# Feed-forward bias added on VectorE in PSUM, second normalisation on Pool

## The chip, the cores and the metric

The kernel runs on one core of one Trainium2 chip. The metric is the time of one execution on the device in microseconds (us). A core has a matrix engine (TensorE, PE in the profile; its weight loads are PEld), VectorE (DVE), ScalarE (ACT), Pool (POOL, GpSimd) and SyncE (SP), which only issues transfers. Each works through its own instructions in program order; semaphores hold them together. Matrix products land in PSUM, which TensorE, VectorE and ScalarE reach in this kernel; everything else lies in SBUF.

## What is computed

The reference is one transformer block with modulated layer norms over 32 sequences of 512 tokens and 256 channels. Cut to the half that matters here:

```python
h = _layernorm(x) * (1 + cb) + sb                      # modulated norm, per sequence
h = layer_norm(h, ln1_g, ln1_b)                        # a second norm on top
h = einsum('bsd,hd->bsh', h, ternary_quant(w1)) + b1   # up: 256 -> 1024
h = gelu(h)
h = layer_norm(h, ln2_g, ln2_b)
out = einsum('bsh,dh->bsd', h, ternary_quant(w2)) + b2 # down: 1024 -> 256
x = x + gb * out
```

Ahead of it stands attention with 16 heads (`x = x + ga * attention(...)`), which the change does not touch.

## The kernel before

The program has two phases, one after the other: attention over all 32 batches (one batch is one sequence), then the feed-forward phase, function `ffn_phase`. Only the second is changed.

A batch of 512 tokens is four tiles of 128 tokens. The loop over `b` has four steps `t` for each batch, and it is a software pipeline: in step (b, t) each engine works on several batches at once. The order of each engine's work is written out by hand in five loops, one for each engine, and all of them walk through the same (b, t).

TensorE, step (b, t): the four transposes of chunk 2t of batch b-1 (`transpose_u`, L1236; a chunk is 128 of the 1024 hidden columns); the up product of tile t of batch b (`up`, L1224 to L1228) into one of two PSUM buffers `up_ps`; the transposes of chunk 2t+1; in steps 0 and 2 the transposes of half of the normalised input of batch b+1 (`transpose_h`, L1212); the down product of tile t of batch b-2 (`down`, L1246 and L1247) into the only buffer `down_ps`. Each product is done twice, with the high and the low part of the activations (`h_hi` and `h_lo`, `u_hi` and `u_lo`). The ternary weights are exact. The bias enters the up product as one more product for each 512 columns: a matrix of ones times `bias1`, whose rows 0 and 1 hold the bias in two parts and whose other rows are zero (L1224).

ScalarE, step (b, t): `round_u` of chunk 2t (PSUM to `u_hi`, L1017); in steps 1 and 3 `round_h` (L1025); `square` of the tile before (L1033, sum of squares); `gelu` of tile t (L1041, from `up_ps`); `round_u` of chunk 2t+1; in steps 0 and 1 two tiles of `normalise_x` (L1048).

VectorE, step (b, t): `take_mean` (L1154) on the finished down product; `rest_of_u` of chunk 2t (L1148, the low part); `scale_and_gate` (L1164, which sets `down_ps` free and gives Pool its input); in steps 0 and 2 four `bn_stats` (L1108); in steps 1 and 3 `rest_of_h` (L1143); in step 3 `normalise_h` (L1137, the second normalisation, four tiles); small ones: `minus_mean_over_std` (L1130, tile `f_mmr`) in step 0, `variance_eps` (L1120), `variance_u` (L1125); `rest_of_u` of chunk 2t+1; last, in steps 0 and 2, four `bn_aggr` (L1114).

Pool, step (b, t): `add_out` (L954, adds the finished tile to the residual); in step 0 `add_constant` (L961 and the big L964, 128x1024); in step 1 `inverse_std` and `scale_x` (L971); in step 2 `shift_x` (L976); in step 3 two more inverse standard deviations.

The waits that matter for the change: `up` of tile t waits for `gelu` of tile t-2; `gelu` waits for `up`; `transpose_u` of chunk 0 waits for all four `gelu` of its batch, and of any chunk c for `rest_of_u` of chunk c-2; `rest_of_u` waits for `round_u`; `down` waits for `scale_and_gate` of the tile before; `transpose_h` waits for `normalise_h`; `normalise_x` waits for `minus_mean_over_std`.

Of the kernel before, what the change touches and what calls it, by code (L numbers as in the profile page):

```python
# [5 lines left out]
F32 = mybir.dt.float32  # L6
# [817 lines left out]
def ffn_phase(nc, io, keep, ctx):  # L824
# [7 lines left out]
    def sem(name):  # L832
# [28 lines left out]
    u_lo = [sb(f"f_ulo{i}", [P, KH, T], F32R) for i in range(2)]  # L861
    y = [sb(f"f_y{i}", [P, C]) for i in range(2)]
    tern1, tern2 = sb("tern1", [P, KC * HID], F32R), sb("tern2", [P, KH * C], F32R)
    b1_two, b1_s = sb("b1_two", [2, HID]), sb("b1_s", [2, HID])
    b1_hi, bias1 = sb("b1_hi", [2, HID], F32R), sb("bias1", [P, HID], F32R)
    ones = sb("ones", [P, P], F32R)
    minus_row1 = sb("minus_row1", [2, 1])
    ln1_g, ln1_b = sb("ln1_g", [P, KC]), sb("ln1_b", [P, KC])
    ln2_g, ln2_b, b2_all = sb("ln2_g", [P, KH]), sb("ln2_b", [P, KH]), sb("b2_all", [P, C])
    gain2 = sb("gain2", [P, KH])  # L870
    bias_l = sb("bias_l", [P, KC, 2])
    shift_l, gain_l = (u[0][:, i, :].rearrange("p (c j) -> p c j", j=P) for i in range(2))
    const_row, mean_row = sb("const_row", [P, C]), sb("mean_row", [P, C])
    up_ps = [pb(f"up_ps{i}", 2 * 512) for i in range(2)]
# [15 lines left out]
    xt_ok, hhi_ok, hlo_ok, up_ok, gelu_ok, usq_ok, urs_ok, ut_ok, uhi_ok, ulo_ok, down_ok, mean_ok, y_ok, out_ok = (  # L890
        sem("f_" + n) for n in ("xt", "hhi_ok", "hlo_ok", "up", "gelu", "usq_ok", "urs_ok", "ut", "uhi_ok", "ulo_ok",
                                "down", "mean_ok", "y_ok", "out_ok"))
    uve_ok, pow_ok = sem("f_uve_ok"), sem("f_pow_ok")
    const_in, tern_in, chain, factors_ok, const_ps_ok, const_ok = (
        sem("f_" + n) for n in ("const_in", "tern_in", "chain", "factors", "const_ps", "const"))

# [12 lines left out]
    with nc.Block() as block:  # L909
        @block.sync  # L910
        def _(sp):
            def small_constants():
                for a, n in ((ln1_g, "ln1_g"), (ln1_b, "ln1_b"), (ln2_g, "ln2_g"), (ln2_b, "ln2_b")):
                    sp.dma_start(a[:, :], io[n]).then_inc(const_in, 16)
                sp.dma_start(b1_two[:, :], io["b1"].partition_broadcast(2)).then_inc(const_in, 16)
                sp.dma_start(b2_all[:, :], io["b2"].partition_broadcast(P)).then_inc(const_in, 16)

            def ternary_weights():
                sp.dma_start(tern1[:, :].bitcast(F32), io["tern"][:, 0:KC * HID]).then_inc(tern_in, 16)
                sp.dma_start(tern2[:, :].bitcast(F32), io["tern"][:, KC * HID:]).then_inc(tern_in, 16)  # L920

            for b in BATCHES:
                n = b + 5
                if there(n):
                    wait(sp, xh_ok, n - 2)
                    sp.dma_start(x1[n % 3][:, :, :], x1_d[n]).then_inc(x1_in[n % 3], 16)
                n = b + 4
                if there(n):
                    wait(sp, h0_ok, n - 1)
                    sp.dma_start(shift_scale[n % 2][:, :, :],  # L930
                                 mod_rows[n, 3 * C:5 * C].rearrange("(a c) -> a c", a=2).partition_broadcast(P)).then_inc(ss_in[n % 2], 16)
                if b == -5:
                    small_constants()
                if b == -4:
                    ternary_weights()
                n = b - 3
                if there(n):
                    sp.wait_ge(out_ok, NT * (n + 1))
                    sp.dma_start(out_d[n], base[n % 3][:, :, :]).then_inc(out_left[n % 3], 16)
                n = b  # L940
                if there(n):
                    wait(sp, y_ok, NT * (n - 2))
                    sp.dma_start(gate[n % 3][:, :], mod_rows[n, 5 * C:6 * C].partition_broadcast(P)).then_inc(gate_in[n % 3], 16)
                    wait(sp, out_left[n % 3], 16 * (n // 3))
                    sp.dma_start(base[n % 3][:, :, :], x1_d[n]).then_inc(base_in[n % 3], 16)
            for i in range(3):
                sp.wait_ge(out_left[i], 16 * len(range(i, NB, 3)))

        @block.gpsimd
        def _(pool):  # L950
# [28 lines left out]
            def inverse_std(i, n):  # L979
                pool.wait_ge(ve_ok[i], n + 1)  # L980
                wait(pool, (xh_ok, h1_ok)[i], n)
                pool.tensor_tensor(rs[i][:, :], ve[i][:, :], half_pow[:, :], ALU.pow).then_inc(rs_ok[i], 1)

            def inverse_std_u(n):
                pool.wait_ge(uve_ok, n + 1)
                wait(pool, y_ok, NT * (n - 1))
                pool.tensor_tensor(urs[n % 2][:, :], uve[:, :], half_pow[:, :], ALU.pow).then_inc(urs_ok, 1)
# [3 lines left out]
            for b in BATCHES:  # L991
                for t in range(NT):
# [10 lines left out]
                        scale_x(b + 3)  # L1003
                    if t == 2 and there(b + 3):
                        shift_x(b + 3)
                    if t == 3 and there(b + 4):
                        inverse_std(0, b + 4)
                    if t == 3 and there(b - 1):
# [3 lines left out]
        def _(act):  # L1012
# [21 lines left out]
                               accum_out=usq[n % 2][:, t:t + 1]).then_inc(usq_ok, 1)  # L1034

            def gelu(n, t):
                act.wait_ge(up_ok, NT * n + t + 1)
                if t == 0:
                    wait(act, ut_ok, KH * (n - 1))
                    wait(act, y_ok, NT * (n - 3))  # L1040
                act.activation(u[n % 2][:, t, :], up_ps[t % 2][:, :], ACT.Gelu, scale=inv_scale[:, 0:1],  # L1041
                               accum_out=usum[n % 4][:, t:t + 1]).then_inc(gelu_ok, 1)
# [27 lines left out]
        def _(dve):  # L1070
# [9 lines left out]
            def factors():  # L1080
                dve.wait_ge(const_in, 16 * 6)
                link(dve.tensor_scalar(gain2[:, :], ln2_g[:, :], inv_scale[:, 1:2], HID ** 1.5, ALU.mult, ALU.mult))
                dve.tensor_copy(gain_l[:, :, :], gain2[:, :].unsqueeze(2).to_broadcast([P, KH, P]))
                dve.tensor_copy(bias_l[:, :, :], ln1_b[:, :].unsqueeze(2).to_broadcast([P, KC, 2]))
                dve.tensor_copy(shift_l[:, :, :], ln2_b[:, :].unsqueeze(2).to_broadcast([P, KH, P])).then_inc(factors_ok, 1)
                link(dve.tensor_scalar(ones[:, :], ident[:, :], 0.0, 1.0, ALU.mult, ALU.add))
                link(dve.tensor_scalar(minus_row1[:, :], ident[0:2, 1:2], -1.0, None, ALU.mult))

            def constants():
                dve.wait_ge(const_ps_ok, 1)  # L1090
                link(dve.scalar_tensor_tensor(out=b1_s[:, :], in0=b1_two[:, :], scalar=scale[0:2, 0:1],
                                              in1=up_ps[0][0:2, :], op0=ALU.mult, op1=ALU.add))
                link(dve.tensor_copy(b1_hi[:, :], b1_s[:, :]))
                link(dve.tensor_scalar(bias1[:, :], tern1[:, 0:HID].bitcast(F32), 0.0, None, ALU.mult))
                dve.scalar_tensor_tensor(out=bias1[0:2, :], in0=b1_hi[:, :].bitcast(F32), scalar=minus_row1[:, 0:1],
                                         in1=b1_s[:, :], op0=ALU.mult, op1=ALU.add)
                dve.scalar_tensor_tensor(out=const_row[:, :], in0=down_ps[:, 0:C], scalar=inv_scale[:, 1:2],
                                         in1=b2_all[:, :], op0=ALU.mult, op1=ALU.add)
                dve.tensor_scalar(mean_row[:, :], down_ps[:, C:2 * C], -1.0 / HID, None, ALU.mult).then_inc(const_ok, 1)
# [30 lines left out]
                dve.scalar_tensor_tensor(out=minus_mr[:, :], in0=mv[0][:, :, 0], scalar=-1.0, in1=rs[0][:, :],  # L1130
                                         op0=ALU.mult, op1=ALU.mult).then_inc(mmr_ok, 1)

            def normalise_h(n):
                dve.wait_ge(rs_ok[1], n + 1)
                wait(dve, xt_ok, KC * n)
                for t in range(NT):
                    ins = dve.tensor_scalar(h1[:, t, :], h0[n % 2][:, t, :], mv[1][:, t, 0:1], rs[1][:, t:t + 1],  # L1137
                                            ALU.subtract, ALU.mult)
                ins.then_inc(h1_ok, 1)

            def rest_of_h(n, k):
                dve.wait_ge(hhi_ok, KC * n + k + 1)
                dve.scalar_tensor_tensor(out=h_lo[n % 2][:, k, :], in0=xt_ps[:, :], scalar=ln1_g[:, k:k + 1],  # L1143
# [2 lines left out]
            def rest_of_u(n, c):  # L1146
                dve.wait_ge(uhi_ok, KH * n + c + 1)
                dve.scalar_tensor_tensor(out=u_lo[n % 2][:, c, :], in0=ut_ps[c % 2][:, :], scalar=gain2[:, c:c + 1],  # L1148
                                         in1=u_hi[n % 2][:, c, :].bitcast(F32), op0=ALU.mult, op1=ALU.subtract).then_inc(ulo_ok, 1)

            def take_mean(n, t):
                tile = NT * n + t
# [14 lines left out]
            for b in BATCHES:  # L1167
                for t in range(NT):
# [8 lines left out]
                        rest_of_u(b - 1, 2 * t)  # L1177
                    if there(n):
                        scale_and_gate(n, last)
                    if t == 0 and there(b + 2):  # L1180
                        dve.wait_ge(h0_ok, b + 3)
                        statistics(1, b + 2, h0[b % 2])
# [2 lines left out]
                        statistics(0, b + 4, x1[(b + 4) % 3])  # L1185
                    if t in (1, 3) and there(b + 1):
                        rest_of_h(b + 1, t // 2)
                    if t == 3 and there(b + 2):
                        normalise_h(b + 2)
                    if t == 3 and there(b + 4):  # L1190
                        variance_eps(0, b + 4)
                    if t == 0 and there(b + 3):
# [13 lines left out]
        def _(pe):  # L1206
# [8 lines left out]
            def up(n, t):  # L1215
# [5 lines left out]
                tok = slice(P * t, P * t + P)  # L1221
                for half in range(2):
                    out = up_ps[t % 2][:, 512 * half:512 * half + 512]
                    pe.matmul(out, ones[:, :], bias1[:, 512 * half:512 * half + 512], start=True, stop=False)  # L1224
                    for k in range(KC):
                        w = tern1[:, HID * k + 512 * half:HID * k + 512 * half + 512]
                        pe.matmul(out, h_lo[n % 2][:, k, tok], w, start=False, stop=False)  # L1227
                        ins = pe.matmul(out, h_hi[n % 2][:, k, tok], w, start=False, stop=(k == KC - 1))  # L1228
                ins.then_inc(up_ok, 1)

# [20 lines left out]
            pe.wait_ge(factors_ok, 1)  # L1251
            for half in range(2):
                for k in range(KC):
                    pe.matmul(up_ps[0][0:2, 512 * half:512 * half + 512], bias_l[:, k, :],  # L1254
                              tern1[:, HID * k + 512 * half:HID * k + 512 * half + 512].bitcast(F32),
                              start=(k == 0), stop=(k == KC - 1))
            for i, factor in enumerate((shift_l, gain_l)):
# [115 lines left out]
```

## Time and profile before

| | |
|---|---|
| median of 3 runs | 2566.52 us (2563.85 to 2566.69) |
| profiled execution | 2558.76 us, its span 2557.0 us |
| feed-forward phase in the span | about 1802 to 2557 us |
| TensorE busy, whole span | 2437.5 us (95%), mean granted clock 0.979 |
| VectorE / ScalarE / Pool busy | 1792.0 (70%) / 1513.6 (59%) / 856.4 us (33%) |

The span runs from the first to the last instruction of the profiled execution; the difference to its time lies around the span. Rows of a list in order of time give start, duration, engine, line, operation, output and inputs with their shapes, and in brackets the engine's idle time before it with what ended that. A row of several like instructions is marked x2, x4. The matrix products overlap in the records, so their price is the distance from start to start, or the piece that the chain of waits gives them. The granted clock is a share of the full 2.4 GHz.

### The profile page before, as it was taken

The numbers are of one execution on the slowest core, as the hardware profiler recorded it, in microseconds if no ns is written. First come the engines' busy times: TensorE is split into PE (matmuls) and PEld (weight loads), VectorE is DVE, ScalarE is ACT, GpSimd is POOL, SyncE is SP. The second block draws the span as 40 slices with busy tenths as digits, with TensorE's granted clock in tenths as the row PEclk, the third lists the DMA queues.
The fourth block names the chain that finished last, engine by engine and source line by source line (L and its number), as shares of the span: only waits on it lengthen the run. The fifth ranks groups of instructions, "written<-read, shape, count | busy, mean of one in ns | idle before, by whom it ended". The sixth has DMA issues, their size and how long they took to land. (4 is left out here: it accounts for less than half of the span.)

```text
span 2557.0 us, 60835 instructions
## 1 busy us (share of the span) xinstructions
PE 2437.5 (95%) x23622; PEld 1721.7 (67%) x23622; DVE 1792.0 (70%) x4281; ACT 1513.6 (59%) x2766; POOL 856.4 (33%) x949
## 2 busy tenths in 40 slices
PE   4999999999999999999999999999499999999997
PEld 2666666666666666666666666665379999999996
DVE  5677777777777777777777777775577777777764
ACT  1455555555555555555555555555288888888873
POOL 2122222122222222222123221222366666666643
PEclk7899999999999999999999999999699999999999
DMA  6323333333332333323334233331323333333211
GB/s 215 95 76 94 93 99 98 81 95 93 93 107 78 93 93 95 108 78 90 95 94 110 79 88 92 94 91 37 124 85 93 93 94 93 94 93 93 77 56 44
DMA packets 202834, 236.07 MB, mean 92 GB/s; under 512 B 38290, under 2 KB 146322, under 8 KB 202292
## 3 DMA queue, kind: packets, MB, share of 16 engines
q1 hardware_dynamic: 193348, 227.71, 31.9%
q0 software_dynamic: 9200, 4.47, 0.7%
q8 instruction: 189, 3.10, 0.5%
q14 instruction: 97, 0.79, 0.1%
HBM read 92.33 MB, written 35.85 MB: 50 GB/s over the span
## 5 line engine op out<-in xcount | busy, mean ns | idle before, releaser
L363 ACT ACTIVATE probs<-ex_bank 128x512 f32<-128x512 f32 x1280 | 742.0, 603 | 757.4 <-PE ex_bank L686 751.6
L643 PE MATMUL mx_bank<-k_st,q_st 63*128 63x256 f32 (+2 forms) x2048 | 716.4, 405 | 36.5 <-DVE row_max L533 12.0
L665 PE MATMUL ex_bank<-q_st,k_st 64*128 64x256 f32 (+2 forms) x2048 | 708.6, 403 | 0.8 <-ACT probs L363 0.6
L643 PEld LDWEIGHTS mx_bank<-k_st,q_st 63*128 63x128 f32 x2048 | 361.8, 187 | 243.3 <-issue 161.1
L528 DVE TENSOR_REDUCE row_max<-mx_bank 128x1 f32<-128x512 f32 x512 | 341.9, 684 | 187.2 <-PE mx_bank L686 186.8
L307 POOL DMA_DIRECT2D q_st<-neg_max x256 | 140.8, 553 | 901.5 <-PE ex_bank L686 834.9
L686 PE MATMUL mx_bank<-masks 64*128 64x64 bf16 (+1 forms) x3584 | 427.6, 200 | 0.0
L686 PE MATMUL ex_bank<-masks 64*128 64x64 bf16 (+1 forms) x3584 | 423.4, 199 | 0.0
L705 PE MATMUL pv_bank<-probs,v_ones 128*32 128x512 f32 (+3 forms) x4096 | 381.4, 445 | 0.1
L665 PEld LDWEIGHTS ex_bank<-q_st,k_st 64*128 64x128 f32 x2048 | 360.1, 186 | 7.4 <-ACT probs L363 3.2
L1148 DVE SCALAR_TENSOR_TENSOR f_ulo<-ut_ps,gain,f_uhi 128x512 fp32r<-128x512 f32 x256 | 192.3, 751 | 193.5 <-ACT f_uhi L1017 193.4
L530 DVE TENSOR_REDUCE row_max<-mx_bank 128x1 f32<-128x128 f32 x512 | 147.5, 288 | 218.0 <-PE mx_bank L686 217.7
L686 PEld LDWEIGHTS mx_bank<-masks 64*128 64x128 bf16 x3584 | 202.3, 96 | 116.2 <-issue 37.6
L531 DVE TENSOR_REDUCE row_max<-mx_bank 128x1 f32<-128x384 f32 x512 | 280.1, 547 | 0.0
L1246 PE MATMUL down_ps<-tern,f_ulo 128*128 128x256 f32 x1024 | 260.4, 292 | 10.9 <-DVE f_y L1164 10.9
L1247 PE MATMUL down_ps<-tern,f_uhi 128*128 128x256 f32 x1024 | 249.8, 282 | 0.0
L1017 ACT ACTIVATE f_uhi<-ut_ps,gain 128x512 fp32r<-128x512 f32 x256 | 174.9, 685 | 103.1 <-PE ut_ps L1236 102.5
L686 PEld LDWEIGHTS ex_bank<-masks 64*128 64x128 bf16 x3584 | 201.0, 95 | 40.5 <-issue 20.9
L1227 PE MATMUL up_ps<-tern,f_hlo 128*128 128x512 f32 x512 | 205.5, 401 | 0.0
L1228 PE MATMUL up_ps<-tern,f_hhi 128*128 128x512 f32 x512 | 203.6, 398 | 0.0
L1246 PEld LDWEIGHTS down_ps<-tern,f_ulo 128*128 128x128 f32 x1024 | 194.5, 190 | 12.6 <-DVE f_y L1164 9.4
L533 DVE TENSOR_REDUCE row_max<-mx_bank 128x2 f32<-128x512 f32 x256 | 169.6, 685 | 38.2 <-PE mx_bank L686 35.3
(156 smaller groups left out, 4906.9 us busy)
## 6 DMA issues: line engine op xcount, KB each, us to landing
q_st<-dense_q_hi SPq DMA_DIRECT2D x512, 64.0 KB, 2.1
k_st<-dense_k_hi SPq DMA_DIRECT2D x512, 64.0 KB, 2.1
x<-in_x SPq DMA_DIRECT2D x32, 512.0 KB, 5.0
q_st<-dense_q_lo SPq DMA_DIRECT2D x256, 64.0 KB, 2.1
k_st<-dense_k_lo SPq DMA_DIRECT2D x256, 64.0 KB, 2.1
res<-in_x SPq DMA_DIRECT2D x32, 512.0 KB, 4.3
x_rows<-res SPq DMA_DIRECT2D x32, 512.0 KB, 3.6
f_x<-x_rows SPq DMA_DIRECT2D x32, 512.0 KB, 3.8
```

What stands on the lines that cost most here:

```text
L363: act.activation(probs[g % 2][:, u, :], ex_bank[u % 2][:, :], ACT.Exp).then_inc(exp_ok, 1)
L528: ins = dve.reduce_max(out[:, v // 2, side, 3:4], bank[:, :], AX.X)
L531: ins = dve.reduce_max(out[:, v // 2, side, 2:3], bank[:, P:512], AX.X)
L643: pe.matmul(bank[:, at:at + keys], q_st[q][rows, pair, P * block_:P * block_ + P], k_st[q][rows, pair, 0:keys], start=(half == 0), stop=False)
L665: pe.matmul(bank[:, at:at + T - first], k_st[q][rows, pair, P * keys:P * keys + P], q_st[q][rows, pair, first:T], start=(half == 0), stop= ...
L686: ins = pe.matmul(blocks, rows_of, moving, start=False, stop=(half == 1))
L705: ins = pe.matmul(pv_bank[g % 2][32 * hh:32 * hh + 32, P * keys:T], v_ones[q][:, keys, HG * g + hh, :], moving, start=(keys == 0), stop=(k ...
L1148: dve.scalar_tensor_tensor(out=u_lo[n % 2][:, c, :], in0=ut_ps[c % 2][:, :], scalar=gain2[:, c:c + 1], in1=u_hi[n % 2][:, c, :].bitcast(F3 ...
L1227: pe.matmul(out, h_lo[n % 2][:, k, tok], w, start=False, stop=False)
L1228: ins = pe.matmul(out, h_hi[n % 2][:, k, tok], w, start=False, stop=(k == KC - 1))
L1246: pe.matmul(down_ps[:, 0:C], u_lo[n % 2][:, c, tok], w, start=(c == 0), stop=False)
L1247: ins = pe.matmul(down_ps[:, 0:C], u_hi[n % 2][:, c, tok], w, start=False, stop=(c == KH - 1))
```

## The change

The up product loses its two bias products for each tile; the first real product starts the accumulation. VectorE gets `add_bias`, an add of the 128x1024 bias to the finished product in PSUM, in place, between `scale_and_gate` and the `bn_stats` of its step; `gelu` waits for it (new semaphore `biased_ok`) and no longer for the product. `bias1` is now the bias on all 128 partitions, worked out once in the setup, where the splitting of the bias falls away. `normalise_h` moves from VectorE's step 3 to Pool, two tiles in step 2 behind `shift_x` and two in step 3 behind `add_out`.

```diff
+            def normalise_h(n, tiles):                     # Pool
+                pool.wait_ge(rs_ok[1], n + 1)
+                wait(pool, xt_ok, KC * n)
+                for t in tiles:
+                    ins = pool.tensor_scalar(h1[:, t, :], h0[n % 2][:, t, :], mv[1][:, t, 0:1], rs[1][:, t:t + 1],
+                                             ALU.subtract, ALU.mult)
+                if t == NT - 1:
+                    ins.then_inc(h1_ok, 1)
...
+                    if t in (2, 3) and there(b + 2):
+                        normalise_h(b + 2, (2 * t - 4, 2 * t - 3))
...
             def gelu(n, t):
-                act.wait_ge(up_ok, NT * n + t + 1)
+                act.wait_ge(biased_ok, NT * n + t + 1)
...
+                link(dve.scalar_tensor_tensor(out=bias1[:, :], in0=b1_all[:, :], scalar=scale[:, 0:1],
+                                              in1=up_ps[0][:, :], op0=ALU.mult, op1=ALU.add))
...
+            def add_bias(n, t):                            # VectorE
+                dve.wait_ge(up_ok, NT * n + t + 1)
+                dve.tensor_tensor(up_ps[t % 2][:, :], up_ps[t % 2][:, :], bias1[:, :], ALU.add).then_inc(biased_ok, 1)
...
                     if there(n):
                         scale_and_gate(n, last)
+                    if there(b):
+                        add_bias(b, t)
...
-                    if t == 3 and there(b + 2):
-                        normalise_h(b + 2)
...
-                    pe.matmul(out, ones[:, :], bias1[:, 512 * half:512 * half + 512], start=True, stop=False)
                     for k in range(KC):
-                        pe.matmul(out, h_lo[n % 2][:, k, tok], w, start=False, stop=False)
+                        pe.matmul(out, h_lo[n % 2][:, k, tok], w, start=(k == 0), stop=False)
...
-                    pe.matmul(up_ps[0][0:2, 512 * half:512 * half + 512], bias_l[:, k, :],
+                    pe.matmul(up_ps[0][:, 512 * half:512 * half + 512], bias_l[:, k, :],
```

## Rows read from the trace of the kernel before

**Rows 1.** Busy us (instructions) of five batches: PE, PEld, DVE, ACT, POOL; clock, DMA share, GB/s.

```profile
1995.62:2102.42 106.80, 106.80 (x723) 96.77 (x722) 78.10 (x210) 87.01 (x151) 68.76 (x55) 1.00 0.32 93
```

**Rows 2.** Chain of waits by line, 2100 to 2150 us: share of the time.

```profile
by line: PE up_ps L1227 18.9%; PE up_ps L1228 18.5%; PE down_ps L1247 17.2%; PE down_ps L1246 17.2%; PE ut_ps L1236 16.4%; PE up_ps L1224 8.9%; PE xt_ps_f L1212 3.5%
```

**Rows 3.** The same chain in order of time: start, length, what.

```profile
2104.24 0.44 PE ut_ps L1236 x4
2104.68 0.24 PE up_ps L1224
...
2107.02 0.44 PE ut_ps L1236 x4
2107.45 0.44 PE xt_ps_f L1212 x4
2109.80 0.44 PE ut_ps L1236 x4
```

**Rows 4.** ScalarE in order of time, steps 1 and 2 of a batch.

```profile
2101.93 1.12 ACT L1041 ACTIVATE f_u<-up_ps,inv_scale 128x1024 f32<-128x1024 f32 x1
...
2103.04 0.68 ACT L1017 ACTIVATE f_uhi<-ut_ps,gain 128x512 fp32r<-128x512 f32 x1
2103.61 1.08 ACT L1048 ACTIVATE f_xh<-f_x,f_mmr,f_rs 128x256 f32<-128x256 f32 x2
2104.71 0.69 ACT L1017 ACTIVATE f_uhi<-ut_ps,gain 128x512 fp32r<-128x512 f32 x1
```

**Rows 5.** VectorE in order of time, one batch and the next one's step 0.

```profile
2103.75 0.75 DVE L1148 SCALAR_TENSOR_TENSOR f_ulo<-ut_ps,gain,f_uhi 128x512 fp32r<-128x512 f32 x1 [1.39 <-ACT f_uhi L1017]
...
2104.48 0.48 DVE L1154 SCALAR_TENSOR_TENSOR down_ps<-mean_row,f_usum,down_ps 128x256 f32<-128x256 f32 x1
2105.44 0.75 DVE L1148 SCALAR_TENSOR_TENSOR f_ulo<-ut_ps,gain,f_uhi 128x512 fp32r<-128x512 f32 x1 [0.47 <-ACT f_uhi L1017]
2106.11 0.48 DVE L1164 SCALAR_TENSOR_TENSOR f_y<-down_ps,f_urs,f_gate 128x256 f32<-128x256 f32 x1
...
2112.71 1.38 DVE L1137 TENSOR_SCALAR f_h<-f_h,f_mv,f_rs 128x256 f32<-128x256 f32 x4
...
2116.78 0.48 DVE L1164 SCALAR_TENSOR_TENSOR f_y<-down_ps,f_urs,f_gate 128x256 f32<-128x256 f32 x1
2117.18 1.40 DVE L1108 BATCH_NORM_STATS2 f_stats<-f_h 128x6 f32<-128x256 f32 x4
2118.49 0.29 DVE L1130 SCALAR_TENSOR_TENSOR f_mmr<-f_mv,f_rs 128x4 f32<-128x4 f32 x1
...
2120.21 0.37 DVE L1114 BATCH_NORM_AGGREGATE f_mv<-f_stats 128x2 f32<-128x6 f32 x4
```

**Rows 6.** Groups by line, setup: form, xcount, busy us, mean ns, idle before.

```profile
L1095 DVE SCALAR_TENSOR_TENSOR bias<-b_hi,minus_row,b_s 2x1024 fp32r<-2x1024 f32 x1 | 1.3, 1271 | 0.0
L1091 DVE SCALAR_TENSOR_TENSOR b_s<-b_two,scale,up_ps 2x1024 f32<-2x1024 f32 x1 | 1.3, 1269 | 8.9 <-PE down_ps L1259 8.9
...
L1094 DVE TENSOR_SCALAR bias<-tern 128x1024 fp32r<-128x1024 f32 x1 | 0.7, 694 | 0.0
```

**Rows 7.** Pool and VectorE in order of time, an early batch and a steady one.

```profile
1862.06 2.38 POOL L964 TENSOR_TENSOR f_base<-f_base,f_gc 128x1024 f32<-128x1024 f32 x1
...
1862.92 1.54 DVE L1130 SCALAR_TENSOR_TENSOR f_mmr<-f_mv,f_rs 128x4 f32<-128x4 f32 x1
...
2117.34 0.73 POOL L954 TENSOR_TENSOR f_base<-f_base,f_y 128x256 f32<-128x256 f32 x1 [1.09 <-DVE f_y L1164]
...
2118.90 2.41 POOL L964 TENSOR_TENSOR f_base<-f_base,f_gc 128x1024 f32<-128x1024 f32 x1
```

**Rows 8.** TensorE in order of time: its first wait on gelu.

```profile
1859.08 1.10 PE L1236 MATMUL ut_ps<-ident,f_u 128*128 128x128 f32 x4 [2.73 <-ACT f_u L1041]
```

**Rows 9.** Busy us by engine and clock, columns as rows 1: filling, tail.

```profile
1860.00:1866.00 6.00, 6.00 (x29) 4.97 (x29) 4.13 (x9) 4.13 (x8) 4.11 (x3) 0.79 0.52 151
...
2519.00:2551.00 32.00, 21.13 (x164) 19.32 (x163) 14.05 (x26) 6.54 (x11) 9.93 (x11) 1.00 0.10 34
```

More of the change, by code:

```diff
@@ L863, in ffn_phase @@
     tern1, tern2 = sb("tern1", [P, KC * HID], F32R), sb("tern2", [P, KH * C], F32R)
[L864 to L867, printed above, removed]
+    b1_all, bias1 = sb("b1_all", [P, HID]), sb("bias1", [P, HID])
     ln1_g, ln1_b = sb("ln1_g", [P, KC]), sb("ln1_b", [P, KC])
@@ L870, in ffn_phase @@
     gain2 = sb("gain2", [P, KH])
-    bias_l = sb("bias_l", [P, KC, 2])
+    bias_l = sb("bias_l", [P, KC, P])
     shift_l, gain_l = (u[0][:, i, :].rearrange("p (c j) -> p c j", j=P) for i in range(2))
@@ L892, in ffn_phase @@
                                 "down", "mean_ok", "y_ok", "out_ok"))
-    uve_ok, pow_ok = sem("f_uve_ok"), sem("f_pow_ok")
+    uve_ok, pow_ok, biased_ok = sem("f_uve_ok"), sem("f_pow_ok"), sem("f_biased")
     const_in, tern_in, chain, factors_ok, const_ps_ok, const_ok = (
@@ L914, in small_constants @@
                     sp.dma_start(a[:, :], io[n]).then_inc(const_in, 16)
-                sp.dma_start(b1_two[:, :], io["b1"].partition_broadcast(2)).then_inc(const_in, 16)
+                sp.dma_start(b1_all[:, :], io["b1"].partition_broadcast(P)).then_inc(const_in, 16)
                 sp.dma_start(b2_all[:, :], io["b2"].partition_broadcast(P)).then_inc(const_in, 16)
@@ L1083, in factors @@
                 dve.tensor_copy(gain_l[:, :, :], gain2[:, :].unsqueeze(2).to_broadcast([P, KH, P]))
-                dve.tensor_copy(bias_l[:, :, :], ln1_b[:, :].unsqueeze(2).to_broadcast([P, KC, 2]))
+                dve.tensor_copy(bias_l[:, :, :], ln1_b[:, :].unsqueeze(2).to_broadcast([P, KC, P]))
                 dve.tensor_copy(shift_l[:, :, :], ln2_b[:, :].unsqueeze(2).to_broadcast([P, KH, P])).then_inc(factors_ok, 1)
-                link(dve.tensor_scalar(ones[:, :], ident[:, :], 0.0, 1.0, ALU.mult, ALU.add))
-                link(dve.tensor_scalar(minus_row1[:, :], ident[0:2, 1:2], -1.0, None, ALU.mult))
             def constants():
                 dve.wait_ge(const_ps_ok, 1)
[L1091 to L1096, printed above, removed]
+                link(dve.scalar_tensor_tensor(out=bias1[:, :], in0=b1_all[:, :], scalar=scale[:, 0:1],
+                                              in1=up_ps[0][:, :], op0=ALU.mult, op1=ALU.add))
                 dve.scalar_tensor_tensor(out=const_row[:, :], in0=down_ps[:, 0:C], scalar=inv_scale[:, 1:2],
@@ L1131, in minus_mean_over_std @@
                                          op0=ALU.mult, op1=ALU.mult).then_inc(mmr_ok, 1)
[L1133 to L1139, printed above, removed]
             def rest_of_h(n, k):
```

## The prediction, made before the result was known

> **What bounds the kernel now.** The change touches the feed-forward phase alone, so I read one steady stretch of it, five batches long, by busy time per engine [rows 1]. TensorE is busy for all 106.80 us of it at granted clock 1.00 (the 2.4 GHz level), so a batch takes 106.80 / 5 = 21.36 us. ScalarE (87.01), VectorE (78.10) and Pool (68.76) have room. The chain of waits says the same: in this phase it runs through TensorE's lines alone, and the bias product, L1224, is 8.9% of it [rows 2]. Read in order of time, the chain gives TensorE's price of each piece [rows 3]: a set of four transposes 0.44 us, the up product of a tile 2107.02 - 2104.68 = 2.34 us for ten products (0.234 us each), the down product 2109.80 - 2107.45 - 0.44 = 1.91 us. Two lists of instructions in order of time, ScalarE's [rows 4] and VectorE's [rows 5], then give what one step of four costs on the engines that get the new work. Both queues work strictly in program order, and that order is the heart of what follows.
>
> **What goes from TensorE.** Two of ten products in each tile, eight a batch: 8 x 0.234 = 1.87 us [rows 3]. Were TensorE still the bound, a batch would take 21.36 - 1.87 = 19.49 us.
>
> **What VectorE gets.** Four adds a batch of 128x1024, one input in PSUM, one in SBUF, result to PSUM; no row has that form. Nearest are the 1024-wide scalar_tensor_tensor of the setup, one with an input in PSUM, one without: 1.269 and 1.271 us [rows 6]. Writing to PSUM adds nothing visible: take_mean, which writes there, and scale_and_gate, which writes to SBUF, both take 0.48 us for 256 columns [rows 5]. As bounds, 0.69 us, the 1024-wide tensor_scalar of the same setup [rows 6], and 4 x 0.48 = 1.92 us, four such 256-wide pieces. I take 1.28, since the nearest rows have its width and two tensor inputs. The Trainium skill (VectorE: DVE Perf Modes, The TRN2 errata) gives an fp32 add of N columns in SBUF as (N + 151) / 0.96 ns, an estimate of 1.22 us here; by it a batch comes out about 0.2 us shorter than below.
>
> What goes is the normalisation, 1.38 us a batch [rows 5]. VectorE's busy time becomes 15.62 - 1.38 + 4 x 1.28 = 19.4 us a batch: by busy time alone it would tie with TensorE.
>
> **The loop that the add closes.** Before, gelu waited for TensorE alone. Now it waits for VectorE, and both queues hold other work behind it. In step t of batch b:
>
> - ScalarE runs gelu(t), and only behind it round_u of chunk 2t+1 of the batch before;
> - VectorE's rest_of_u of chunk 2t+1 waits for that rounding;
> - behind it, in VectorE's order, stand take_mean, rest_of_u of chunk 2t+2, scale_and_gate and then the next step's add.
>
> So from add to add there is a chain without TensorE in it. Its price: add 1.28 and hand-over 0.04; gelu until the rounding starts 2103.04 - 2101.93 = 1.11 [rows 4]; rounding to the start of rest_of_u 2103.75 - 2103.04 = 0.71 [rows 4, 5]; rest_of_u until the next starts 2106.11 - 2105.44 = 0.67; take_mean 0.40 (its 0.48 less the 0.08 by which a VectorE instruction starts before the last one's row ends, as from 2116.78 to 2117.18); rest_of_u 0.67; scale_and_gate 0.40 [rows 5]. Sum 5.28 us, four times a batch: 21.1. On top:
>
> - steps 0 and 2 have the four bn_aggr ahead of take_mean, 0.37 - 0.07 = 0.30 each [rows 5];
> - in steps 0 and 1 ScalarE does two normalise_x rows between the roundings. After the add's start: odd rounding at 1.28 + 0.04 + 1.11 = 2.43, its end in the queue at 3.00 (2103.61 - 2103.04 = 0.57), normalise_x 1.0, the next rounding at 4.0 and rest_of_u at 4.71 [rows 4]. VectorE would be there at 4.51 in step 0 and 4.21 in step 1, so it waits 0.20 and 0.50.
>
> Steps: 5.78, 5.78, 5.58, 5.28; a batch 22.42 us. That is already above today's 21.36, while TensorE needs only 19.49. The bn_stats, rest_of_h and the small ones fall in the 1.9 us between the end of the add and the rounding (an add leaves the queue after 1.20, bn_stats takes 1.31 [rows 5], together 2.51 of 3.14). The small ones cost nothing there, unless one is held.
>
> **One is held.** In step 0 VectorE computes minus_mr (L1130, 128x4) behind the bn_stats. Today it starts 2118.49 - 2116.78 = 1.71 us after scale_and_gate starts [rows 5], just ahead of Pool's big add L964, which runs from 2.12 to 4.53 us after it [rows 7]. In an early batch it started while L964 ran and took 1.54 us, to 1864.46, where L964 ended at 1864.44 [rows 7]: Pool held it off. With the add in between it starts 1.20 us later, at 2.91, in the middle of L964, whose start does not move (Pool's add_out waits for scale_and_gate and the rest follows). It ends at about 4.55, that is 4.15 after the add's start. ScalarE's normalise_x waits for it: start 4.19, out at 5.19, rounding, rest_of_u at 5.90, next add at 5.90 + 0.67 + 0.40 = 6.97. Step 0 becomes 6.97 and a batch 6.97 + 5.78 + 5.58 + 5.28 = 23.6 us, 2.25 more than today. The Trainium skill (SBUF — State Buffer, Who interferes with whom) says that a Vector instruction with two SBUF inputs, as this one, is blocked for the whole of a GpSimd instruction that reads SBUF, and that one SBUF input beside PSUM, as in the bias add, is not. The early row agrees; by the rule a batch is 23.6, without it 22.4.
>
> **What Pool gets.** Four 128x256 normalisations a batch. No row has one; 0.73 us is the add of that size with two tensor inputs [rows 7], so 2.9 us at that price, and at twice it 5.8. Pool idles (106.80 - 68.76) / 5 = 7.6 us a batch [rows 1]. They stand behind shift_x in step 2 and add_out in step 3. The transposes that read h1 come in step 0 of the next batch, over 2 us after their end at 0.73. The inverse standard deviation queued behind them feeds minus_mr, also more than 2 us later. I take nothing, and no gain either, since VectorE's 1.38 us leave step 3 where it waits for the rounding.
>
> **Ends.** The setup loses on VectorE a fill of 0.69, a second product of 1.27 [rows 6], a cast, and one normalisation of 1.38 [rows 5]; it gains a broadcast of the bias to 128 partitions instead of 2 ahead of the ternary weights, and 128 stationary columns for 2. No row prices these; between nothing and the saving, I take 2 us gained. Batches 0 to 2 fill the pipeline: about 1 us more each, the add's latency. Batches 29 to 31 have neither minus_mr nor normalise_x: together 1 us more.
>
> **Sum.** Batches 3 to 28: 26 x 2.25 = 58.5; filling +3; last three +1; setup -2: +60.5 us. Against the profiled execution's 2558.76 that is 2619. Its span is 2557.0, and the 1.76 around it stay. The median of the runs is 7.8 us above the profiled one, and the forecast is for the median: 2566.5 + 60.5 = 2627.
>
> **Rivals.**
> - *minus_mr is not held* (Pool later by 0.8 us, or VectorE earlier): 22.42 a batch, 26 x 1.06 + 2 = +30, so 2596. For it: today it slips through. Against: the start falls 0.8 us inside L964's run. 17%.
> - *TensorE's clock falls.* TensorE now idles 23.6 - 19.5 = 4.1 us a batch, most at once in step 0, where the down product waits for scale_and_gate (some 1.8 us). After a wait of 2.73 us in an early batch [rows 8] the stretch that followed shows clock 0.79; the tail, with a third of its time idle, shows 1.00 [rows 9]. If each batch lost up to 1.5 us to the 1.2 GHz level and the slack took half: 26 x 0.75 = 20 more, 2647; at worst 2666. 11%.
> - *Faster: the add is cheap.* At the 0.69 us bound the loop loses 0.59 a step; with minus_mr ahead of L964, 22.42 - 4 x 0.59 = 20.06 a batch, 26 x -1.3 = -34 and little at the ends: 2531. It decides at 22.42 - 4 x (1.28 - d) = 21.36, d = 1.01 us; with minus_mr held, three steps shrink and d must fall to about 0.5. For it only the tensor_scalar's row; against it every two-input row. 6%.
> - *No change*, an add near 1.0 us with minus_mr free: 2566. 4%.
>
> The forecast itself has 62%; its own range, from an add of 1.22 to 1.33 us and the ends, is 2617 to 2638. With the first rival and the nearer part of the second the range is 2590 to 2655. Within 0.2% (5 us) counts as no change, about what a measurement of this kernel can tell: faster 6%, same 4%, slower 90%.
>
> **What would show it.** TensorE busy for about 83% of the steady stretch instead of all, with waits at the down product on f_y and at the first transposes on f_u; a batch of 23.6 us; the new add at about 1.28 us; ScalarE's gelu waiting for the add; VectorE's rest_of_u waiting for ScalarE in each step; minus_mr at about 1.6 us ending with L964 in nearly every batch. The forecast is wrong if the add takes 1.0 us or less, if minus_mr stays at 0.3 us, or if TensorE's clock drops.

## The result, and the profile after

The changed kernel takes 2632.38 us (median of 4 runs, 2631.98 to 2637.95) against 2565.18 us of the kernel before in the same comparison: ratio 1.0274, 95% interval 1.0247 to 1.0301. It is slower by 67 us between the medians. Between the profiled executions it is 2632.67 - 2558.76 = 73.9 us: attention ends 1.6 us later (Pool's first instruction of the feed-forward phase starts at 1803.92 instead of 1802.30), and the phase itself is 72.3 us longer.

Busy us and instruction counts of the kernel after, columns as in [rows 1, 9]: two steady stretches of 100 us and one of the filling.

```profile
2000.00:2100.00 100.00, 87.17 (x573) 75.08 (x571) 85.90 (x179) 72.61 (x126) 78.82 (x65) 1.00 0.29 82
2200.00:2300.00 100.00, 89.14 (x569) 77.22 (x567) 85.05 (x178) 72.75 (x127) 76.90 (x62) 0.97 0.31 87
...
1863.00:1883.00 20.00, 15.87 (x69) 12.00 (x67) 13.62 (x30) 14.23 (x25) 14.28 (x11) 0.80 0.25 72
```

TensorE was busy without a gap in [rows 1]; now no engine is. No engine is full and the kernel is slower, so a loop of waits must bound it. The chain of waits of 2100 to 2150 us, by line, shows that loop ("issue" is time in which the engine of the chain waited for nothing that the profile shows). TensorE, all of it in [rows 2], has left it:

```profile
by line: issue 21.6%; DVE up_ps L1147 14.6%; ACT f_uhi L1025 12.5%; ACT f_u L1049 12.3%; DVE f_mmr L1132 8.7%; DVE f_ulo L1142 8.4%; ACT f_xh L1056 6.8%; DVE f_y L1162 6.2%; DVE f_stats L1110 5.6%; DVE down_ps L1152 3.9%; DVE f_mv L1116 1.1
```

The lines: add L1147, gelu L1049, round_u L1025, rest_of_u L1142, take_mean L1152, scale_and_gate L1162, minus_mr L1132, normalise_x L1056. The waits of 1950 to 2450 us (21 batches; us in total, times, longest) name the same places:

```profile
ACT f_u L1049 <- DVE up_ps L1147: 96.9, 84, 1.4
DVE f_ulo L1142 <- ACT f_uhi L1025: 73.4, 105, 1.1
...
PE down_ps L1243 <- DVE f_y L1162: 46.9, 54, 1.6
ACT f_xh L1056 <- DVE f_mmr L1132: 33.0, 21, 1.7
...
PE ut_ps L1233 <- ACT f_u L1049: 4.3, 21, 0.2
```

VectorE in order of time, one batch from step 0 to the next, answers [rows 5]:

```profile
2102.76 0.47 DVE L1162 SCALAR_TENSOR_TENSOR f_y<-down_ps,f_urs,f_gate 128x256 f32<-128x256 f32 x1
2103.16 1.22 DVE L1147 TENSOR_TENSOR up_ps<-up_ps,bias 128x1024 f32<-128x1024 f32 x1
2104.28 1.40 DVE L1110 BATCH_NORM_STATS2 f_stats<-f_h 128x6 f32<-128x256 f32 x4
2105.60 2.25 DVE L1132 SCALAR_TENSOR_TENSOR f_mmr<-f_mv,f_rs 128x4 f32<-128x4 f32 x1
...
2110.64 1.22 DVE L1147 TENSOR_TENSOR up_ps<-up_ps,bias 128x1024 f32<-128x1024 f32 x1
...
2116.33 1.22 DVE L1147 TENSOR_TENSOR up_ps<-up_ps,bias 128x1024 f32<-128x1024 f32 x1
...
2121.78 1.23 DVE L1147 TENSOR_TENSOR up_ps<-up_ps,bias 128x1024 f32<-128x1024 f32 x1
...
2126.97 1.22 DVE L1147 TENSOR_TENSOR up_ps<-up_ps,bias 128x1024 f32<-128x1024 f32 x1
```

The steps, add to add, are 7.48, 5.69, 5.45 and 5.19 us; the batch is 2126.97 - 2103.16 = 23.81 us instead of 21.36. Pool up to the big add of the same step 0 (scale_x L968, second normalisation L985, add_out L951, big add L961) answers [rows 7]:

```profile
2090.93 2.38 POOL L968 TENSOR_TENSOR f_h<-f_xh,f_ss 128x1024 f32<-128x1024 f32 x1 [1.05 <-ACT f_xh L1056]
...
2096.35 2.43 POOL L985 TENSOR_SCALAR f_h<-f_h,f_mv,f_rs 128x256 f32<-128x256 f32 x2
...
2099.48 2.43 POOL L985 TENSOR_SCALAR f_h<-f_h,f_mv,f_rs 128x256 f32<-128x256 f32 x2
2101.87 1.03 POOL L979 TENSOR_TENSOR f_rs<-f_ve,f_half_pow 128x4 f32<-128x4 f32 x1
2102.88 1.01 POOL L993 TENSOR_TENSOR f_urs<-f_uve,f_half_pow 128x4 f32<-128x4 f32 x1
2103.85 0.74 POOL L951 TENSOR_TENSOR f_base<-f_base,f_y 128x256 f32<-128x256 f32 x1
...
2105.44 2.39 POOL L961 TENSOR_TENSOR f_base<-f_base,f_gc 128x1024 f32<-128x1024 f32 x1
```

Read the two lists side by side. minus_mr, 512 numbers, starts at 2105.60 and ends at 2107.85; the big add runs until 2107.83. And Pool never waited here: its queue came from the normalisations straight into the output add, which starts 1.09 us behind scale_and_gate's start, where it was 0.56 us before [rows 5, 7].

This closes a second loop, which goes through Pool. scale_x waits for normalise_x, which waits for minus_mr. The minus_mr of the batch before ended at 2084.03, scale_x started 6.90 us later at 2090.93, and from there Pool worked without a pause for 16.90 us to the end of the big add, with which the next minus_mr ends: 23.80 us together. The chain above does not show this loop, as no semaphore stands between the big add and minus_mr. Where TensorE's granted clock differed between two batches (0.93 from 2224.61 to 2248.76, 1.00 from there to 2272.25), minus_mr shows which loop holds:

```profile
2224.61 2.25 DVE L1132 SCALAR_TENSOR_TENSOR f_mmr<-f_mv,f_rs 128x4 f32<-128x4 f32 x1
...
2248.76 1.92 DVE L1132 SCALAR_TENSOR_TENSOR f_mmr<-f_mv,f_rs 128x4 f32<-128x4 f32 x1
...
2272.25 2.22 DVE L1132 SCALAR_TENSOR_TENSOR f_mmr<-f_mv,f_rs 128x4 f32<-128x4 f32 x1
```

The starts are 24.15 and 23.49 us apart, the ends 23.82 and 23.79. What comes late on VectorE is held less long, and the pace stays that of the loop through Pool. This is read from the trace; of the runs below, e1 takes the normalisations out of that loop.

In the filling TensorE waits for Pool's normalisations. TensorE of the kernel after, the second batch's input transposes:

```profile
1849.27 1.11 PE L1210 MATMUL xt_ps_f<-ident,f_h 128*128 128x128 f32 x4 [4.29 <-POOL f_h L985]
```

### The profile page after: what moved, and what is told of

It is laid out like the page before. It is cut to its first block and busy times, and to the rows that moved or that the text cites. A ratio compares the mean times of both kernels' runs of the same rounds, so it can differ in the third digit from the quotient of the medians.

```text
span 2630.9 us, 60476 instructions
## 1 busy us (share of the span) xinstructions
PE 2428.9 (92%) x23366; PEld 1689.9 (64%) x23366; DVE 1924.8 (73%) x4276; ACT 1512.5 (57%) x2766; POOL 1009.4 (38%) x1077
## 5 line engine op out<-in xcount | busy, mean ns | idle before, releaser
L1243 PE MATMUL down_ps<-tern,f_ulo 128*128 128x256 f32 x1024 | 272.0, 302 | 70.3 <-DVE f_y L1162 69.6
L1142 DVE SCALAR_TENSOR_TENSOR f_ulo<-ut_ps,gain,f_uhi 128x512 fp32r<-128x512 f32 x256 | 191.5, 748 | 123.7 <-ACT f_uhi L1025 123.6
L1243 PEld LDWEIGHTS down_ps<-tern,f_ulo 128*128 128x128 f32 x1024 | 202.0, 197 | 91.2 <-DVE f_y L1162 88.1
L1244 PE MATMUL down_ps<-tern,f_uhi 128*128 128x256 f32 x1024 | 259.5, 289 | 0.0
L1049 ACT ACTIVATE f_u<-up_ps,inv_scale 128x1024 f32<-128x1024 f32 x128 | 143.0, 1117 | 153.7 <-DVE up_ps L1147 153.7
L1224 PE MATMUL up_ps<-tern,f_hlo 128*128 128x512 f32 x512 | 217.9, 426 | 1.6 <-DVE f_hlo L1137 1.6
L1244 PEld LDWEIGHTS down_ps<-tern,f_uhi 128*128 128x128 f32 x1024 | 202.9, 198 | 0.0
```

The lines of the kernel that those rows point to most:

```text
L1224: pe.matmul(out, h_lo[n % 2][:, k, tok], w, start=(k == 0), stop=False)
L1243: pe.matmul(down_ps[:, 0:C], u_lo[n % 2][:, c, tok], w, start=(c == 0), stop=False)
L1244: ins = pe.matmul(down_ps[:, 0:C], u_hi[n % 2][:, c, tok], w, start=False, stop=(c == KH - 1))
```

## The experiments

Each ran against the kernel before on the same chip, in several sessions; the kernel before had medians of 2557.7 to 2565.2 us in them. The ratio is to the kernel before of the same session, and where two runs of different sessions are set against each other the batch is the firmer number. A batch is the distance from the ninth minus_mr of the trace to the last, divided by 23; the kernel before has 21.36 by it and the kernel after 23.80.

| run | second normalisation | order changed | batch, us | median, us | ratio to before (95%) |
|---|---|---|---|---|---|
| after | Pool | no | 23.80 | 2632.38 | 1.0274 (1.0247 to 1.0301) |
| e1 | VectorE | no | 23.35 | 2614.98 | 1.0205 (1.0182 to 1.0228) |
| e2, bias products kept | Pool | no | 21.36 | 2565.59 | 1.0017 (1.0001 to 1.0033) |
| e3 | Pool | rounding first | 20.70 | 2548.85 | 0.9950 (0.9930 to 0.9970) |
| e4, no bias at all | Pool | no | 19.50 | 2506.76 | 0.9787 (0.9762 to 0.9811) |
| e5 | VectorE | minus_mr first | 22.15 | 2583.48 | 1.0096 (1.0076 to 1.0117) |
| e6 | VectorE | rounding first | 22.2 | 2577.59 | 1.0070 (1.0052 to 1.0087) |
| e7 | VectorE | both | 20.35 | 2531.15 | 0.9892 (0.9870 to 0.9913) |
| e8 | Pool | both | 20.73 | 2543.82 | 0.9939 (0.9920 to 0.9958) |
| e9, e5 with a second add | VectorE | minus_mr first | 27.3 | 2747.25 | 1.0728 (1.0711 to 1.0746) |
| e10, e8 with Pool reordered | Pool | both | 20.65 | 2546.23 | 0.9943 (0.9927 to 0.9959) |

**e1: the bias alone.** The normalisation goes back to VectorE.

```diff
-                    if t in (2, 3) and there(b + 2):       # Pool
-                        normalise_h(b + 2, (2 * t - 4, 2 * t - 3))
...
+                    if t == 3 and there(b + 2):            # VectorE
+                        normalise_h(b + 2)
```

> The bias add on VectorE, the normalisation left on VectorE's step 3 as before. Theory (the chain add, gelu, rounding, rest_of_u, scale_and_gate through two queues in order is the loss; Pool's normalisations only start the big add of the constant later): steps 6.95, 5.7, 5.45 and 5.4 us, a batch 23.5 us against 21.36 before and 23.8 with the whole change; the whole run 55 to 60 us slower than before. Rival (the loss comes from Pool, whose normalisations take 1.23 us each): no slower than before, a batch 19.5 to 21.4 us.

Measured: 51.8 us above before between the medians (55 to 60 expected), batch 23.35. Groups by tile of e1: duration of minus_mr (ns, least, median, most), first and last start:

```profile
L1121 DVE SCALAR_TENSOR_TENSOR f_mmr<-f_mv,f_rs x32: 139/1707/1732, 1811.2 to 2494.2; 128x4 f32<-128x4 f32 x32
```

and that of the kernel after:

```profile
L1132 DVE SCALAR_TENSOR_TENSOR f_mmr<-f_mv,f_rs x32: 144/2234/2256, 1811.0 to 2510.2; 128x4 f32<-128x4 f32 x32
```

With Pool on time minus_mr takes 1.7 us instead of 2.2, and step 0 is 6.94 instead of 7.48. So the bias add makes some 52 us, and moving the normalisation another 17.4 (2632.38 - 2614.98; the phases of the two profiled executions differ by as much), although it takes 1.38 us a batch off VectorE.

**e2: the normalisation alone, bias products kept.**

> The normalisation on Pool, the bias still by two products a tile. Theory: TensorE stays the bound at 21.36 us a batch; within 5 us of before, the first batches some 2 us later since Pool's normalisation is on their chain. Rival (Pool's normalisations are the loss): minus_mr is held off in step 0 and a batch takes 22 us or more, the run 20 us slower or more.

Busy us of e2, 2000 to 2100:

```profile
2000.00:2100.00 100.00, 100.00 (x676) 90.57 (x675) 70.85 (x179) 82.56 (x143) 85.63 (x71) 1.00 0.33 97
```

TensorE is full and the batch unchanged at 21.36, with Pool at 86 of 100 us. The 0.17% lie in the filling: the ninth minus_mr comes 3.6 us later after Pool's first instruction than before, and the phase is 3.6 us longer. In the steady part the move costs nothing alone and 0.45 us a batch beside the add (23.80 - 23.35).

**e3: ScalarE's second rounding of a step ahead of the gelu.** On the kernel after.

```diff
-                    if there(b):
-                        gelu(b, t)
                     if there(b - 1):
                         round_u(b - 1, 2 * t + 1)
+                    if there(b):
+                        gelu(b, t)
```

> The changed kernel with one swap in ScalarE's order: round_u of chunk 2t+1 ahead of gelu of tile t. Theory (rounding queued behind a gelu that waits for the add is what closes the loop; in step 0 the held minus_mr sets the end by itself): step 0 stays at 7.5 us, the others fall to 5.15, 5.1 and 4.7, a batch 22.4 us; 35 us slower than before, 35 faster than the changed kernel. Rival (VectorE is simply full): a batch stays at 23.8 us.

Measured: 2548.85 us, faster than the kernel before, and more than was expected: the hold, expected to stay, was gone as well. VectorE of e3 at a step 0:

```profile
2118.48 0.48 DVE L1162 SCALAR_TENSOR_TENSOR f_y<-down_ps,f_urs,f_gate 128x256 f32<-128x256 f32 x1
2118.96 1.23 DVE L1147 TENSOR_TENSOR up_ps<-up_ps,bias 128x1024 f32<-128x1024 f32 x1
...
2121.41 0.45 DVE L1132 SCALAR_TENSOR_TENSOR f_mmr<-f_mv,f_rs 128x4 f32<-128x4 f32 x1
```

Pool of e3 at the same step:

```profile
2120.41 0.74 POOL L951 TENSOR_TENSOR f_base<-f_base,f_y 128x256 f32<-128x256 f32 x1
2121.11 0.74 POOL L958 TENSOR_TENSOR f_gc<-f_gate,const_row 128x256 f32<-128x256 f32 x1
2121.99 2.42 POOL L961 TENSOR_TENSOR f_base<-f_base,f_gc 128x1024 f32<-128x1024 f32 x1
```

Pool is now 1.9 us behind scale_and_gate, and minus_mr ends at 2121.86, with the small L958 (2121.85) and 0.13 us ahead of the big add. So far this is a reading of two lists; e6 tests it.

**e4: no bias.** The add is left out and gelu waits for the product; the output lacks the up bias.

> The changed kernel without add_bias and without any bias in the up product (that part of the computation is left out); gelu waits for the product alone. Theory: with the add gone nothing but TensorE's own work is left in the chain, 19.5 to 20 us a batch, 40 to 50 us faster than before; minus_mr is held at most until the small product of gate and constant ends, as before. Rival (the loss is Pool's normalisations or minus_mr alone): slower than 21.4 us a batch still.

Batch 19.50 us with TensorE at 100.00 of 100 us: TensorE's saving is 21.36 - 19.50 = 1.86 us a batch, and with no add between the product and the gelu all of it is had, with the normalisation on Pool too. The time is 56.4 us below before (40 to 50 expected).

**e5: minus_mr right behind scale_and_gate, ahead of the add.** On e1.

```diff
+                    if t == 0 and there(b + 3):
+                        minus_mean_over_std(b + 3)
                     if there(b):
                         add_bias(b, t)
...
-                    if t == 0 and there(b + 3):
-                        minus_mean_over_std(b + 3)
```

> The kernel with the bias added by VectorE and the second normalisation on VectorE (batch 23.33 us), with one line of VectorE's order moved: in step 0 minus_mr is issued right behind scale_and_gate, ahead of the add, where Pool has not yet begun its big add. If the long first step is the hold of minus_mr by Pool's big add, minus_mr takes about 0.2 us, step 0 comes down from 6.94 to about 5.8 us and the batch to about 22.2 us (5.8 + 5.69 + 5.45 + 5.25): some 28 us off the kernel, about 2587. If the hold was hidden and something else makes step 0 long (TensorE's down products, the statistics), the batch stays at 23.3 us and the time at about 2615.

The same group of e5:

```profile
L1121 DVE SCALAR_TENSOR_TENSOR f_mmr<-f_mv,f_rs x32: 148/153/692, 1817.9 to 2468.1; 128x4 f32<-128x4 f32 x32
```

minus_mr takes 0.15 us, the steps are 5.70, 5.68, 5.45 and 5.32, the batch 22.15. The hold costs 1.20 us a batch (23.35 - 22.15), 31.2 us over 26 batches; the medians, of two sessions, differ by 31.5 (2614.98 - 2583.48). Without it the loop through the add alone is still 0.8 us a batch above TensorE's old pace.

**e6: the rounding first, on e1, minus_mr at its old place.**

> Bias on VectorE, the second normalisation on VectorE, and ScalarE's second rounding of a step ahead of the gelu; minus_mr at its old place. The run with the same order of ScalarE and the normalisation on Pool came to 20.7 us a batch with minus_mr at 0.45 us, because Pool was so late that minus_mr ran ahead of its big add. If that reading holds, Pool is on time here (its add of the output some 0.56 us behind scale_and_gate), minus_mr falls into the big add again and takes 1.5 to 2.5 us, step 0 is 6.5 to 7 us and the batch about 22 us: about 2582. If instead the order of ScalarE alone frees minus_mr, the batch is 20.7 to 21 us and the time about 2549 to 2557.

Batch 22.2 us, 2577.59: the hold is back. VectorE of e6, step 0:

```profile
2106.36 1.70 DVE L1121 SCALAR_TENSOR_TENSOR f_mmr<-f_mv,f_rs 128x4 f32<-128x4 f32 x1
```

Pool of e6:

```profile
2104.08 0.73 POOL L951 TENSOR_TENSOR f_base<-f_base,f_y 128x256 f32<-128x256 f32 x1
...
2105.65 2.39 POOL L961 TENSOR_TENSOR f_base<-f_base,f_gc 128x1024 f32<-128x1024 f32 x1
```

minus_mr ends at 2108.06 and the big add at 2108.04. So in e3 it was Pool's lateness that let minus_mr through, not the order on ScalarE: with the normalisation on Pool, the late Pool cost time in the kernel after and saved some in e3, depending on which Pool instruction minus_mr met.

**e7 and e8: both changes of order**, with the normalisation on VectorE and on Pool.

> Both changes of order (minus_mr ahead of the add in step 0, ScalarE's second rounding ahead of the gelu), normalisation on VectorE. With the hold gone and gelu out of the loop between the two roundings, the batch is limited by VectorE's own work, 19.5 to 20 us of it, and by TensorE's 19.5 us: 20.5 to 21 us a batch, about 2545. If the loop through the add and the gelu still bounds the step, the batch is about 22.2 us as with minus_mr moved alone.

> Both changes of order with the normalisation on Pool. VectorE then has some 18.3 us of work in a batch and TensorE 19.5, so if order and the hold were all that cost time the batch comes close to TensorE's 19.5 to 20.2 us: 2510 to 2530. If Pool (about 18.4 us of work a batch, in one queue) sets the pace once minus_mr no longer does, by coming late with the output add or with the big add, the batch stays at about 20.7 us and the time at about 2549.

e7 is the fastest that computes everything: 2531.15 us, 1.1% below before, its batch of 20.35 a little under the 20.5 to 21 expected. It is still 0.85 us a batch above e4. About half of its chain of waits of 2100 to 2200 us lies on VectorE, but no run takes that rest apart. Busy us of e7:

```profile
2000.00:2100.00 100.00, 98.97 (x668) 87.98 (x667) 94.02 (x228) 86.22 (x148) 67.13 (x54) 1.00 0.33 95
```

e8, with 5.9 us of each 100 less on VectorE than e7 (88.1), is 12.7 us slower, as its second expectation had it. Its chain of waits in order of time (start, length, what) shows where it waits:

```profile
2104.65 0.60 ACT f_xh L1056
...
2105.32 2.40 POOL f_h L968
...
2108.37 2.38 POOL f_h L973
2110.75 1.11 POOL f_h L985
...
2115.06 1.22 POOL f_h L985
2116.28 1.00 POOL f_rs L979
2117.29 0.02 issue
2117.31 0.06 DVE f_mmr L1132
```

From normalise_x through Pool's scale_x, shift_x, four normalisations and the inverse standard deviation to the next minus_mr: a loop of one batch that the move to Pool has lengthened. Whether this loop alone sets the batch is what e10 asks.

**e9: the add twice.** On e5; the first of the two writes a tile that nobody reads.

```diff
+                link(dve.tensor_tensor(junk[:, :], up_ps[t % 2][:, :], bias1[:, :], ALU.add))
                 dve.tensor_tensor(up_ps[t % 2][:, :], up_ps[t % 2][:, :], bias1[:, :], ALU.add).then_inc(biased_ok, 1)
```

> The kernel with minus_mr ahead of the add and the normalisation on VectorE (batch 22.13 us, steps of some 5.5 us), with a second add of the same shape on VectorE ahead of the real one in every step: it reads the up product and the bias and writes a tile that nobody reads. If the steps are a loop that passes through the add (add, gelu, round_u, rest_of_u, take_mean, rest_of_u, scale_and_gate, next add), each grows by the add's whole time, 1.2 to 1.25 us: the batch 27.0 to 27.2 us, some 127 us more, about 2710. If what counts is the sum of VectorE's work (87.9 of each 100 us of the kernel without it, 19.5 us a batch), the idle time takes part of it and the batch becomes 19.5 + 4.9 = 24.4 to 25 us, about 2645 to 2660.

VectorE of e9, the real adds of steps 2, 3, 0 and 1:

```profile
2100.55 1.23 DVE L1146 TENSOR_TENSOR up_ps<-up_ps,bias 128x1024 f32<-128x1024 f32 x1
...
2107.26 1.23 DVE L1146 TENSOR_TENSOR up_ps<-up_ps,bias 128x1024 f32<-128x1024 f32 x1
...
2113.91 1.23 DVE L1146 TENSOR_TENSOR up_ps<-up_ps,bias 128x1024 f32<-128x1024 f32 x1
...
2120.85 1.23 DVE L1146 TENSOR_TENSOR up_ps<-up_ps,bias 128x1024 f32<-128x1024 f32 x1
```

Steps 6.71, 6.65, 6.94: each 1.2 to 1.3 us longer than in e5. Each add costs its whole time though VectorE idles 10.7 of each 100 us (2000 to 2100), so the step is a loop through the add. The total, 163.8 us above e5, was expected at 127: that had counted 26 batches where all 32 have the add (32 x 5.15 = 165).

**e10: Pool's inverse standard deviation ahead of the second pair of normalisations.** On e8.

> Both changes of order with the normalisation on Pool (batch 20.73 us), and Pool's inverse standard deviation of the first normalisation issued ahead of the second pair of normalisations instead of behind it. In the kernel without this, the chain over one batch runs minus_mr, the first normalisation on ScalarE, scale_x, shift_x, four normalisations and the inverse standard deviation on Pool, and back to minus_mr, which waits 0.52 us for it in every batch. If this chain sets the batch, taking two normalisations of 2.42 us out of it ends the wait, and the batch falls to what VectorE, TensorE and the step's loop leave, 20.0 to 20.4 us: 2520 to 2532. If Pool's place elsewhere counts (89 of each 100 us busy), the wait moves to the output adds and the batch stays at 20.7 us, about 2544.

The wait of minus_mr is gone, but the batch stays: 20.65. So the loop through the inverse standard deviation was not all that held e8. Waits of e10, 1950 to 2450:

```profile
PE xt_ps_f L1212 <- POOL f_h L985: 8.1, 24, 0.4
```

The delay moved to TensorE's transposes of that normalised input, a wait that neither theory had named: 0.34 us in each of 24 batches, about as much as e10's batch stands above e7's (0.30). That Pool, 91 of 100 us busy, is late with whatever stands last fits e8 and e10; no run shows it.

## Why the prediction was right, and where it was not

**TensorE's saving**: forecast 1.87 us a batch, e4 shows 1.86. That it would not matter, since the bound moves, holds: TensorE waits at the down product for scale_and_gate and at the first transposes for gelu, as forecast, and is busy 87 of 100 us (forecast 83; the ends of products are modelled, so the share is rough).

**The add**: taken at 1.28 us from the setup's row; it takes 1.22. All of them, least, median and most in ns:

```profile
L1147 DVE TENSOR_TENSOR up_ps<-up_ps,bias x128: 1205/1223/1233, 1845.0 to 2589.4; 128x1024 f32<-128x1024 f32 x128
```

The estimate from the Trainium skill (VectorE: DVE Perf Modes, The TRN2 errata) was 1.22 us. This trace agrees with it, with one operand in PSUM too. The sum went by the setup's row instead and was 0.06 too long in each step; steps 1 to 3 came 0.09 to 0.13 below the forecast (5.69, 5.45, 5.19 for 5.78, 5.58, 5.28), and the rest of that is not taken apart.

**The loop**: shown, with the normalisation on VectorE, by e9 (an add costs its whole time) and by e6 and e7 (with gelu out of it the batch falls by 1.1 us from e1 and by 1.8 from e5). In e3 it falls by 3.1, but there the hold shrank as well. Unheld and with the normalisation on VectorE it gives 22.15 us a batch (e5) where 22.42 was forecast.

**minus_mr**: the mechanism is shown, by the ends of minus_mr that fit those of the big add and by e5, which takes it out of the way. The Trainium skill (SBUF — State Buffer, Who interferes with whom) had it so: a VectorE instruction with two SBUF inputs contends with a Pool instruction that reads SBUF, and the one that came first keeps the other out for its whole length. The traces of the kernel after and of e1 agree: minus_mr takes 1.7 to 2.26 us for 512 numbers in each batch from the seventh on, while the add, with one input in PSUM, stays between 1.205 and 1.233 us in all its 128 records. The size forecast, 1.6 us with step 0 at 6.97, is e1's: 1.7 and 6.94.

**The term that was mis-sized is Pool's normalisation.** It was put at 0.73 us each, with twice that as the far bound, and at no cost. It takes 1.23 us:

```profile
L985 POOL TENSOR_SCALAR f_h<-f_h,f_mv,f_rs 128x256 f32<-128x256 f32 x84 | 102.3, 1227 | 0.0
```

4.9 us a batch, not 2.9. Pool still has 21 idle us in 100, but not at this place: the inverse standard deviation behind the normalisations ends at 2103.89, after scale_and_gate, and the output add and the big add follow 0.53 us late. minus_mr is held that much longer, and step 0 is 7.48 instead of 6.97. "I take nothing" had asked whether Pool's results come in time, and not whether Pool's next instructions would shift, nor whether its queue closes a loop of its own: 6.90 us from the end of minus_mr to scale_x and 16.90 on Pool, 23.80. At 0.73 us a normalisation that loop would be, by estimate, 2.0 us shorter, below e1's 23.35, and would not have shown.

**The ends**, by the start of the ninth minus_mr, where the filling is over (before 1947.61, after 1962.78; less the 1.6 us of attention: 13.6 us). Forecast to that point: -2 of setup, +3, and two held batches at 2.25, together 5.5. The setup did shrink, by 3.8 us (first up product 41.06 us after Pool's first instruction before, 37.29 after; 38.76 in e1). But in the filling Pool's four normalisations stand alone on the way, 4.84 us in one go, and TensorE waits 4.29 us for them in the second batch; in e1 that wait is 0.26, and the ninth minus_mr comes 7.6 us later than before instead of 13.6. So the ends missed by 8.1 us, 6.0 of them from Pool; the other 2.1 are not taken apart. TensorE's granted clock was lower there than before as well (0.80 against 0.92 in the stretch from 1863 to 1883).

Together: filling 13.6, then 23 batches at 2.44 = 56.1, then 2.6 at the end: 72.3 us of phase against a sum of 60.5. The medians differ by 67.2, since the profiled execution of the kernel before was a short one. So part of the closeness is luck. The median of 2632 is 5 us from the forecast where the phase is 12 us from it. And the forecast batch of 23.6 stands near the measured 23.8 because two misses offset: the loop of the add with the hold was priced at 23.61, where e1 with nothing moved to Pool has 23.33 (its four steps), and the loop through Pool, worth 0.45 more, was not in the sum.

**The rivals.** TensorE's clock in the steady part: the ends of minus_mr stay 23.8 us apart where the clock falls to 0.93 in every other batch (2224.61 to 2391.75), and the hold is shorter by what the lower clock takes; so it costs nothing there. That minus_mr goes free of the big add happened in e3, with Pool 1.4 us later behind scale_and_gate than before, more than the rival's 0.8 us. The cheap add is out at 1.22 us; its point of decision was 1.01.

## What to carry to other kernels

An operation moved off the full engine is priced by the loop it closes, not by the room on its new engine: list what stands between it and its next turn on each in-order queue, and if the sum is above the old bound, change the order before the change is given up (here 2632 us became 2531, against 2558 of the kernel before in that session, with two lines moved and the normalisation left on VectorE). An engine with idle time still shifts everything behind an added instruction; look at what comes next on it, whom that holds off, and whether the held one feeds that engine again. A tiny VectorE instruction like minus_mr, with two SBUF inputs, belongs where Pool is known to be between its large ones.

## What was not expected of the hardware

Pool's 128x256 tensor_scalar with two operands that hold one number for each partition takes 1.23 us, against 0.74 us for its add of two tensors of that size and 0.34 us (1.38 for four) for the same normalisation on VectorE. minus_mr takes from 0.14 to 2.26 us for the same 512 numbers, and in e3, e1 and the kernel after it ends within 0.03 us of the Pool instruction it met.
